# Slots spread over the attention pairs, the dispatch table split in two, and the last combines shared between VectorE and GpSimd

## The diff under test

The slots are laid out by places instead of counts: a part's duos now begin at pair 5 of the first batch after the part and go on through pair 3 of the batch that begins the next part (the last interleaved part ends with its own batch), one in each pair, and the rest in tail places 4, 1, 7, 3 in that order. The end of a part's duos and the begin of the next ones thus lie in pairs 3 and 4 of the same batch. The zero fills of the sorted regions are issued at pair 1 instead of at the begin of the batch. The table is made in two functions: the tile table at the end of the part's last batch, as before, and the rows of the results at pair 3 of the next batch. For the 32 tiles left to the end, VectorE does multiplication and addition right behind the weighing; GpSimd issues only the gathers. ScalarE's calls of part_end and part_begin move like TensorE's.

```diff
 PART_TOKENS = max(PARTS) * SEQ
 REGION = PART_TOKENS + P
 PART_TILES = max(PARTS) * TILES
-TABLE_STEPS = 18
+TABLE_STEPS = 16
+TILE_STEPS = 11
 LAST = BATCH - 1
...
 MAX_ROWS = MAX_TILES * P
 
 TAIL_SLOTS = 8
-TAIL_ORDER = (4, 1, 3, 7, 0, 5, 2, 6)
-IN_TAIL = 4
-PAIR_ORDER = (6, 7, 6, 7, 3, 1, 5, 4, 2, 0)
-FIRST_PAIR_ORDER = (6, 7, 6, 7, 5)
-PROLOGUE_PAIR = 4
+TAIL_PLACES = (4, 1)
+MORE_PLACES = (7, 3)
+BEGIN_PAIR = 4
+END_PAIR = 3
+SECOND_IN_PAIR = (7, 6)
 
 
 def plan():
 
     pair_slots, tail_slot, combines = {}, {}, {}
     for k in range(1, len(PARTS)):
-        q, n = FIRST_DUO[k - 1], PARTS[k]
-        for i in range(n):
-            b = PART_FIRST[k] + i
-            count = DUOS[k - 1] * (i + 1) // n - DUOS[k - 1] * i // n
-            order = FIRST_PAIR_ORDER if i == 0 else PAIR_ORDER
-            in_pairs = min(count - IN_TAIL, len(order))
-            assert 0 <= count - in_pairs <= TAIL_SLOTS
-            for p in sorted(order[:in_pairs]):
+        first, end, last = PART_FIRST[k], PART_FIRST[k] + PARTS[k], k + 1 == len(PARTS)
+        pairs = [(b, p) for b in range(first, end) for p in range(PAIRS) if b > first or p > BEGIN_PAIR]
+        if not last:
+            pairs += [(end, p) for p in range(END_PAIR + 1)]
+        wanted = [(b, p, 0) for b, p in pairs]
+        wanted += [(b, PAIRS, u) for u in TAIL_PLACES for b in range(first, end)]
+        wanted += [(b, PAIRS, u) for u in MORE_PLACES for b in range(first, end)]
+        wanted += [(b, p, 1) for p in SECOND_IN_PAIR for b in range(first, end)]
+        q = FIRST_DUO[k - 1]
+        for b, p, u in sorted(wanted[:DUOS[k - 1]]):
+            if p == PAIRS:
+                tail_slot[b, u] = q
+            else:
                 pair_slots.setdefault((b, p), []).append(q)
-                q += 1
-            for u in sorted(TAIL_ORDER[:count - in_pairs]):
-                tail_slot[b, u] = q
-                q += 1
+            q += 1
         assert q == FIRST_DUO[k]
     pending = list(range(BATCH))
     for b in range(PART_FIRST[2], BATCH):
...
 
             def part_begin(k):
 
-                fill_pads(k)
                 b = PART_FIRST[k] + PARTS[k]
                 sp.wait_ge(table_ready.sem, k + 1)
                 sp.wait_ge(scattered.sem, scattered.at(b, 0))
...
                     sp.wait_ge(ln2.sem, ln2.at(b, 0))
                 sp.dma_start(shifts[:], gate_rows(b, 3, 5)).then_inc(shifts_loaded.sem, 16)
                 k = PART_OF[b]
-                if k and b == PART_FIRST[k]:
-                    part_begin(k - 1)
+                first = k and b == PART_FIRST[k]
                 for p in range(PAIRS):
+                    if first and p == 1:
+                        fill_pads(k - 1)
+                    if first and p == BEGIN_PAIR:
+                        if k >= 2:
+                            store_rows(FIRST_DUO[k - 1] - 1)
+                        part_begin(k - 1)
                     if b in COMBINE and p in (4, 5):
                         load_residual(COMBINE[b], p - 4)
                     for q in PAIR_SLOTS.get((b, p), []):
...
                         slot(TAIL_SLOT[b, u])
                     if b in COMBINE and u in (2, 4):
                         store_out(COMBINE[b], 1 + u // 2)
-                if k and b == PART_FIRST[k] + PARTS[k] - 1:
+                if b == LAST:
                     store_rows(FIRST_DUO[k] - 1)
 
             for b in range(BATCH):
                 batch(b)
             store_x1(LAST)
+            fill_pads(len(PARTS) - 1)
             part_begin(len(PARTS) - 1)
 
             def left(s):
...
 
             def table_rows(k):
 
-                pe.wait_ge(table.sem, table.at(k, TABLE_STEPS))
+                pe.wait_ge(table.sem, table.at(k, TILE_STEPS))
                 for i in range(2):
                     ins = mm(ps_o[0:1, i * P:(i + 1) * P], table_f[:, i:i + 1], idn[:], start=True, stop=True)
                 ins.then_inc(table_tr.sem, 1)
...
                         slot_b(slots[1])
                     if p == 0 and b and PART_OF[b] != PART_OF[b - 1]:
                         table_rows(PART_OF[b - 1])
-                    if p == PROLOGUE_PAIR and b and PART_OF[b] != PART_OF[b - 1]:
+                    if p == END_PAIR and PART_OF[b] >= 2 and PART_OF[b] != PART_OF[b - 1]:
+                        part_end(PART_OF[b] - 2)
+                    if p == BEGIN_PAIR and b and PART_OF[b] != PART_OF[b - 1]:
                         part_begin(PART_OF[b - 1])
                 if b < LAST:
                     qkv(b + 1, 0)
...
                     stt(out=y[:, j, :], in0=y[:, j, :], scalar=w[:, j:j + 1], in1=y[:, j - 1, :], op0=ALU.mult, op1=ALU.add)\
                         .then_inc(summed.sem, 1)
 
+            def add_stream(c, t):
+
+                n = combine_no(c, t)
+                y = yg[:, n % 2, TOP_K - 1, :]
+                ve.wait_ge(summed.sem, summed.at(n + 1, 0))
+                if t == 0:
+                    ve.wait_ge(gateb_loaded[c % 2].sem, gateb_loaded[c % 2].at(c // 2 + 1, 0))
+                tt(y, y, gate_b[:, c % 2, :], ALU.mult).then_inc(gated.sem, 1)
+                ve.wait_ge(gated.sem, n + 1)
+                ve.wait_ge(xc_loaded[n % 2].sem, xc_loaded[n % 2].at(n // 2 + 1, 0))
+                tt(xc[:, n % 2, :], xc[:, n % 2, :], y, ALU.add).then_inc(out_ready.sem, 1)
+
             def norm1(b, first):
                 if first:
                     ve.wait_ge(x_loaded.sem, x_loaded.at(b, 16))
...
 
                     if p == 1 and b and PART_OF[b] != PART_OF[b - 1]:
                         table_out(PART_OF[b - 1])
+                    if p == 3 and b and PART_OF[b] != PART_OF[b - 1]:
+                        rows_table(PART_OF[b - 1])
                     if ahead:
                         row_max(b, p + 2, 0)
                     if p + 1 < PAIRS:
...
                 w0 = tile_in_part(b, 0)
                 nc.vector.tensor_copy(place_u[:], place[:, w0:w0 + TILES, :]).then_inc(placed.sem, 1)
 
-            def make_table(k):
+            def table_step(k, i, ins):
+                ins.then_inc(table.sem, 1)
+                ve.wait_ge(table.sem, table.at(k, i))
+
+            def tile_table(k):
 
                 last = PART_FIRST[k] + PARTS[k] - 1
                 ends = counts[:, (last + 1) % 2, :]
                 n, a, b_, tiles, cum, past, held, shift = (T[:, i, :] for i in range(8))
                 wide = [P, EXPERTS, EXPERTS]
                 square = prod[:, :, :, :].rearrange("p t k e -> p (t k) e")
-                nth = PARTS[k] * TILES * TOP_K
-                hot = R[:, :, :].rearrange("p i n -> p (i n)")[:, 0:nth * EXPERTS].rearrange("p (n e) -> p n e", e=EXPERTS)
-                flat_e = expert_of[:, :, :].rearrange("p t k -> p (t k)")[:, 0:nth]
-                flat_p = place[:, :, :].rearrange("p t k -> p (t k)")[:, 0:nth]
-                flat_y = row_y[:, k % 2, :, :].rearrange("p t k -> p (t k)")[:, 0:nth]
                 which, before_, kth, row, used, skip = (tiny[:, i:i + 1] for i in range(6))
-                if k >= 2:
-                    ve.wait_ge(y_done.sem, FIRST_DUO[k - 1])
-                    gathers_done(ve, PART_FIRST[k - 1])
                 ve.wait_ge(router.sem, router.at(last, ROUTER_STEPS))
                 nc.vector.tensor_copy(fill_i[0:1, k % 2, :], ends[0:1, :]).then_inc(fill_known.sem, 1)
 
                 def step(i, ins):
-                    ins.then_inc(table.sem, 1)
-                    ve.wait_ge(table.sem, table.at(k, i))
+                    table_step(k, i, ins)
 
                 step(1, tt(n, ends, region0[:], ALU.subtract))
                 step(2, ts(a, n, 1.0 / P, (P - 1.0) / P - 0.5 + 0.5 / P, ALU.mult, ALU.add))
...
                 nc.vector.reduce_sum(which, past[:, 0:EXPERTS - 1], AX_X)
                 stt(out=a, in0=shift, scalar=float(P), in1=region0[:], op0=ALU.mult, op1=ALU.subtract)
                 step(8, tt(held, cum, past, ALU.mult))
-                nc.vector.tensor_reduce(before_, held[:, 0:EXPERTS - 1], AX_X, ALU.max)
                 nc.vector.tensor_copy(table_f[:, 0:1], which)
-                step(9, tt(hot, flat_e.unsqueeze(2).broadcast_to([P, nth, EXPERTS]),
-                           iota_e[:, :].unsqueeze(1).broadcast_to([P, nth, EXPERTS]), ALU.is_equal))
+                step(9, nc.vector.tensor_reduce(before_, held[:, 0:EXPERTS - 1], AX_X, ALU.max))
                 step(10, tt(kth, tile_n[:, 0:1], before_, ALU.subtract))
-                step(11, stt(out=row, in0=which, scalar=float(REGION // P), in1=kth, op0=ALU.mult, op1=ALU.add))
-                step(12, tt(table_f[:, 1:2], row, used, ALU.mult))
+                stt(out=row, in0=which, scalar=float(REGION // P), in1=kth, op0=ALU.mult, op1=ALU.add)\
+                    .then_inc(row_known.sem, 1)
+                ve.wait_ge(row_known.sem, k + 1)
+                step(11, tt(table_f[:, 1:2], row, used, ALU.mult))
+
+            def rows_table(k):
+
+                a = T[:, 1, :]
```

(38 more changed lines are left out.)

## What the kernel has to compute

```python
x = L0_attn_x                                    # (16, 512, 256), 16 heads of 16
h = _layernorm(x) * (1 + ca) + sa
x = x + ga * _L0_attn_ref(h, w_qkv, w_proj, b_proj)
h = _layernorm(x) * (1 + cb) + sb
x = x + gb * _L0_ffn_ref(h, router_weight, router_bias, w_gate, w_up, w_down)

def _L0_ffn_ref(...):
    combine = _route(xf, router_weight, router_bias)   # 2 of 4 groups, then 4 of 16 experts
    for e in range(E):
        g = xf @ w_gate[e].T
        u = xf @ w_up[e].T
        y_e = silu(g) * u @ w_down[e].T
        out = out + combine[:, e:e + 1] * y_e
```

## Where the time went without the edit

| | before |
|---|---|
| median of 3 runs | 2565.16 us (2560.26 to 2568.47) |
| the profiled execution: its time, its span | 2569.07 us, 2567.0 us |
| busy TensorE (PE) / its weight loads (PEld) | 2139.5 us (83%) / 1343.4 us (52%) |
| busy VectorE (DVE) / ScalarE (ACT) / GpSimd (POOL) | 1415.4 (55%) / 1010.9 (39%) / 925.5 us (36%) |
| mean granted TensorE clock (1 is full) | 0.832 |
| 70 to 550 us, batches without slots: PE busy, clock | 412 of 480 us, 0.73 |
| 1050 to 1650 us, batches with slots: PE busy, clock | 546 of 600 us, 0.88 |
| 2260 to 2460 us, the last part's duos: PE busy, clock | 154.5 of 200 us, 0.93 |
| 2460 to 2567 us, the last 16 tiles: PE / DVE / POOL busy | 0 / 29.0 / 81.7 of 107 us |

### Profiler output for the unedited kernel

The page is one execution under the profiler, slowest core; times in us unless marked ns, Lnnn a source line. Parts: engine busy times, 40 slices in busy tenths (PEclk is TensorE's granted clock), DMA queues, the critical chain, the costliest instruction groups (busy, mean ns, idle before and its releaser), DMA issues. The chain is left out here.

```text
span 2567.0 us, 37907 instructions
## 1 busy us (share of the span) xinstructions
PE 2139.5 (83%) x11408; PEld 1343.4 (52%) x11408; DVE 1415.4 (55%) x3538; ACT 1010.9 (39%) x2036; POOL 925.5 (36%) x1306
## 2 busy tenths in 40 slices
PE   6888888879989899989898998989899989758810
PEld 3454545445646465655656564646556565546600
DVE  3555646465564746475656656575656566513322
ACT  2334343334445344434454453434444444224400
POOL 1114142313141313125262525334252526244467
PEclk8676777778889898979889898969888898879955
DMA  5010111012121213134232323233232223356643
GB/s 182 1 37 31 36 38 34 33 51 82 47 90 54 91 50 99 42 97 122 83 100 78 99 73 113 73 111 114 93 101 79 89 73 110 95 164 193 193 123 114
DMA packets 172241, 223.89 MB, mean 87 GB/s; under 512 B 21872, under 2 KB 151552, under 8 KB 170512
## 3 DMA queue, kind: packets, MB, share of 16 engines
q1 hardware_dynamic: 147472, 154.33, 19.0%
q0 software_dynamic: 24576, 67.14, 8.5%
HBM read 129.03 MB, written 100.75 MB: 90 GB/s over the span
## 5 line engine op out<-in xcount | busy, mean ns | idle before, releaser
L964 ACT ACTIVATE probs<-ps_t 128x512 f32<-128x512 f32 (+1 forms) x768 | 398.1, 526 | 683.9 <-PE ps_t L568 676.8
L574 PE MATMUL ps_s<-KT,QT 64*128 64x256 f32 (+2 forms) x1024 | 463.2, 497 | 35.8 <-DVE mmax L1208 19.2
L568 PE MATMUL ps_t<-QT,KT 64*128 64x256 f32 (+2 forms) x1024 | 432.4, 469 | 68.6 <-DVE mmax L1208 43.6
L1208 DVE TENSOR_REDUCE mmax<-ps_s 128x1 f32<-128x512 f32 (+1 forms) x512 | 316.3, 620 | 157.7 <-PE ps_s L578 138.5
L1733 POOL DMA_INDIRECT sorted_x<-h_tok,place_u x256 | 252.2, 985 | 366.3 <-DVE place_u L1497 301.0
L626 PE MATMUL ps_m<-w_exp,hT 128*128 x1280 | 357.5, 416 | 13.2 <-issue 11.3
L568 PEld LDWEIGHTS ps_t<-QT,KT 64*128 64x128 f32 x1024 | 205.0, 223 | 262.7 <-issue 207.4
L1710 POOL TENSOR_SCALAR_AFFINE_SELECT probs<-probs 128x384 f32<-128x384 f32 x256 | 133.8, 523 | 534.8 <-ACT probs L964 533.7
L1239 DVE SCALAR_TENSOR_TENSOR gt<-gt,ps_m 128x256 f32<-128x256 f32 x160 | 67.0, 418 | 384.5 <-ACT gt L978 384.5
L1749 POOL DMA_INDIRECT yg<-sorted_y,row_y x256 | 246.5, 963 | 88.3 <-issue 56.9
L626 PEld LDWEIGHTS ps_m<-w_exp,hT 128*128 128x128 f32 x1280 | 237.7, 204 | 69.3 <-issue 43.0
(11 more groups left out here) (173 smaller groups left out, 3003.8 us busy)
## 6 DMA issues: line engine op xcount, KB each, us to landing
xs<-sorted_x SPq DMA_DIRECT2D x320, 128.0 KB
sorted_y<-ye SPq DMA_DIRECT2D x160, 256.0 KB, 2.2
x_in<-x SPq DMA_DIRECT2D x16, 512.0 KB, 4.5
x<-x SPq DMA_DIRECT2D x16, 512.0 KB, 3.9
x_dram<-x SPq DMA_DIRECT2D x16, 512.0 KB, 5.3
sorted_x<-zeros SPq DMA_DIRECT2D x64, 128.0 KB
xc<-x_dram SPq DMA_DIRECT2D x64, 128.0 KB
y<-xc SPq DMA_DIRECT2D x64, 128.0 KB, 2.0
```

Source lines behind the costliest of these rows:

```text
L568: t_last = mm(t_bank[:, at:at + SEQ - q0], KT[t_rows, t_pair, kt * P:(kt + 1) * P], QT[t_rows, t_pair, q0:SEQ], start=True, stop=True)
L574: mm(s_bank[:, at:at + n], QT[s_rows, p, qt * P:(qt + 1) * P], KT[s_rows, p, 0:n], start=True, stop=False, skip_group_check=True)
L964: nc.scalar.activation(probs[:, h % PROB_BUFS, at:at + n], ps_t[:, f % 2, 0:n], ACT.Exp, scale=SCALE)\
L1208: ins = nc.vector.tensor_reduce(mmax[:, h, qt:qt + 1], ps_s[:, f % 2, 0:(qt + 1) * P], AX_X, ALU.max)
```

## Timing with the edit

The kernel now needs 2.6% less time.

| | before | changed |
|---|---|---|
| median of the runs | 2566.81 us (4 runs, 2560.26 to 2568.61) | 2500.12 us (4 runs, 2493.37 to 2500.78) |
| ratio to before, 95% interval | | 0.9739 (0.9714 to 0.9763) |
| the profiled execution: its time, its span | 2569.07, 2567.0 us | 2493.37, 2491.3 us |
| mean granted TensorE clock | 0.832 | 0.852 |

The changed kernel is about 67 us faster (62 to 73 by the interval). Its profiled execution is 6.8 us under the median.

A forecast was written before the change was run, and what follows sets the result against it. Three places were taken to have their own limits: GpSimd's pace at the end, VectorE's table work at inner borders, TensorE's work and clock in batches 4 to 15. 2565 - 22 - 6 - 18 = 2519 us, 8 in 10 between 2470 and 2558.

The forecast's parts named there:

- the term for the batches: Attention of batches 4 to 15: one slot in nearly every pair keeps TensorE busy and its clock high; 1.5 us each, 18.
- the price list: Attention batches: slots moved into full pairs cost their whole time, set against a high clock in pairs 0 to 5.
- The strongest way to be slower: Tails stripped of slots fall to the low clock; 12 batches lose 4 us each: 2585 us; slower by over 0.3%: 0.12.
- The borders: Three inner part borders: table operations leave the path ahead of the transposes but remain in pair 3; 2 us each, 6.
- The first step: Inner part borders: three operations of 1.2 us leave the path ahead of the table transposes, 4 us with the small ones.
- The end: Behind the last expert duo: GpSimd sets the pace, VectorE takes multiply and addition, the new loop just fits; 22 us taken.
- The 24 us of the pure sum: At the end, each late tile loses 1.50 us between gathers to multiply, addition and hand-over; 16 tiles make 24 us.

## Looking back

### Why the prediction was right in direction and short in size

The forecast was 2519 us between 2470 and 2558; the kernel measured 2500.1 us against 2566.8, 67 us faster (62 to 73), and 2491.0 in a second set of runs. The time is inside the range, and the side was right. Of its three terms one was right, one wrong, and one three times too small; that the time fell inside is owed in part to the range, since the term for the batches had, in its own words, "an uncertainty larger than the sum".

**The main cause** is the layout of the slots, the places in the attention pairs and tails where a duo of expert tiles is worked off. With the old layout put back and all else as changed, the kernel took 2548.8 us, 16 us under the kernel before; with the new layout and the old end it took 2510.2, 55 under it (56 by the ratio). Within the layout, parting the doubled slots of pairs 6 and 7 in nine of the twelve batches, with nothing else of the new layout, gave 28 us (2548.8 to 2520.8). The rest of the layout, still without the carry of duos into the next part, gave another 34 (2486.8): it parts the doubled slots in the three batches that begin a part, fills pairs 0 and 2, leaves one slot fewer in each tail, and gives those three batches 7 duos instead of 10 and the others 11. These four were not tried one by one. By the traces, 23 us of it lie in the batches 4, 8 and 12 and 13 in the other eight up to batch 14.

**The batches: mis-sized.** The prediction took 1.5 us a batch, 18 in all; the traces show 52.9 us in batches 4 to 14, borders included, 4.8 a batch. The step that failed is the price list. It said that slots moved into full pairs "cost their whole time". Most did not. By itself a duo keeps TensorE busy for 3.9 us (154.5 us for the last part's 40 duos). As the second slot in a pair it cost 6.6 us in pair 6 (17.18 us with two slots, 10.59 with one) and 3.2 in pair 7 (16.54 and 13.33). As the first slot it cost 1.6 us in pair 0 of batch 6, 2.0 in pairs 2 and 4, 4.3 in pair 5 where the clock was at 0.73 and 1.4 where it was at 1.00 (9.77 us), and 0.4 in pair 1 of batch 8, where the extra matmuls were paid by the clock (0.50 without the slot, 1.00 with it, and a slot in pair 0 ahead of it as well). The number of slots is not the whole of it: pair 7, which took 10.27 us without a slot at a clock of 1.00 (batch 1), paid 3.1 for the first one too. Ten duos made a batch 16.7 us longer before (batches 1 and 6: 122.9 and 139.6) and 13.2 changed (123.1 and 136.3). The prediction had seen that the clock falls where there are no slots, and left that without a price; it expected one slot in each pair to keep the clock high, and in batch 6 that held for pairs 0 and 1 (0.50 to 0.82, 0.79 to 1.00), while pairs 2 to 4 were at 1.00 already and pair 5 was not lifted (0.77 to 0.73). That TensorE's loop shape sets its clock is in the Trainium skill, "TensorE: Matmul & The Clock Gate", section "Loop structure matters more than you think"; pair 1 of batch 8 agrees that the clock goes with what the loop holds (0.50 and 1.00), though TensorE did not stand idle at the low level there (busy for 7.13 of 7.22 us).

**The tails: the feared loss did not come.** The strongest way to be slower was that tails, with two or three slots instead of four, fall to the low clock and lose 4 us a batch. The clock did fall, from 0.95 to 0.84 in batch 6, and the tail still got shorter, 56.35 to 54.62 us; in the eight batches among 4 to 14 that do not begin a part the tails fell by 27.4 us in all. A tail without slots takes 52.4 to 53.6 us in batches 0 to 2, so the four slots of batch 6 in the kernel before cost about 0.7 to 1.0 us each: the tail waits on other engines (TensorE was busy for 44.5 of 53.6 us in that of batch 1). The clock does count in it: with the same three slots the tail of batch 13 took 53.5 us at 0.95 in the first profile of the changed kernel and 56.3 at 0.87 in the second.

**The borders: wrong.** The prediction took 6 us for the table being made in two pieces: at each of three borders 4 us leave the path ahead of the table's transposes, part of it comes back in pair 3, and 2 us are saved. The first step held: with the old layout and the table in two pieces, pair 0 of batch 4 took 11.39 us against 15.46 before, 4.1 less. The step that failed is how much comes back: pair 3 took 11.04 us against 5.56, 5.5 more, because the three operations of 1.2 us now stand ahead of the row maxima, for which TensorE waited 4.1 us (4.08 in batch 12 of the changed kernel). With the table in one piece again the kernel took 2489.8 us, ratio 0.9700 (0.9677 to 0.9723), no slower than the changed one in either set (0.9739 and 0.9725).

**The end: right.** Predicted 22 us from a loop in which GpSimd only gathers; the stretch behind the last duo fell from 113.4 to 92.5 us, 20.9. With both operations put back on GpSimd it was 113.0 us again. The loop did just fit: GpSimd waited for VectorE's additions 0.7 us in all there. The 24 us of the pure sum were not reached because some gathers took longer, 65.5 us for 64 of them instead of 62.3 (more on this below).

**The carry of duos over the part border**, which looks like a part of the gain because batch 4 fell from 149.4 to 134.1 us, is none. Without it the kernel took 2486.8 us, against 2491.0 for the changed kernel on the same chip; the intervals of the ratios overlap, and all five runs without it are below all five with it. Batch 4 lost four slots, and batch 8 paid for them, in pair 0 (15.56 us with the slot, 7.27 without) and in pair 3 (18.08 and 11.05).

What stays open: why pair 5 takes 12.6 us at a clock of 0.73 in some batches and 9.8 at 1.00 in others of the same kernel, and how the 34 us are shared by thinner tails, pairs 0 and 2, and the emptier batches at the borders. Neither was tried.

### What to carry to other kernels

Price filler work by the place, not by its own length: the same duo cost 0.4 us in a pair that had run at the low clock and followed another filled one, 2.0 in one that had short waits, 3.2 to 6.6 as the second one in a pair, and 8.3 in the pair that begins a part. So spread it one by one over the stretches where TensorE waits or runs slowly, and read those from windows cut at the loop's own boundaries. When an operation is moved off one wait, look for the wait that it stands ahead of in its new place; and when an engine issues gathers at the end of a program, give the arithmetic between them to an idle one.

### What the runs showed of the hardware that was not expected

- Gathers of GpSimd can be slower beside VectorE operations that read two tensors. In the last stretch of the changed kernel the 35 gathers that ran beside nothing or began beside the tensor_scalar took 0.947 us; 14 beside the multiply-and-add with two tensor inputs took 1.09 on average, and 14 beside the multiply and the addition took 1.14, up to 1.20. In all they took 3.2 us more than in the kernel before, about the difference between the 24 us of the sum and the 20.9 measured. It is not so for each: four of the first 14 took 0.95, as did most gathers that began beside this operation in the kernel before. What decides it stays open. The Trainium skill, "GPSIMD Engine Reference", section "1. Specifications", states that GpSimd shares its SBUF interfaces with VectorE and contends with instructions that have two SBUF inputs; the trace agrees for most of these gathers, with these numbers, and not for all.
- TensorE can be busy and stay at the low level: pair 0 of batch 6 in the kernel before shows 7.33 of 7.51 us busy at 0.50, 1.2 GHz, behind a tail's end in which it was busy for 4.03 of 5.48 us; with a slot in that pair the clock was 0.82.
- The clock makes the time of one kernel vary in steps. The changed kernel's batch 7 took 135.0 us in the first profile, with pair 5 at 0.73, and 132.7 in the second, with pair 5 at 1.00.
